# Second decoder layer's self-attention: input projection by 512-token groups with the expert sum on TensorE, output projection in two f16 parts

## What was changed

The input projection gets a function of its own. It works by pairs of 128-feature halves over one 512-token group, 20 pairs in all, with weights and activations each split into two f16 parts and three f16 products a term in place of one f32 product. The gated sum of expert rows goes to TensorE: ScalarE scales an identity matrix by each gate, and a matmul with it adds the gathered rows in PSUM. There are 20 gather buffers, four buffers for the upper and four for the lower half, and every store covers all 128 partitions; SyncE's queue stores the upper halves and ScalarE's queue the lower ones. The output projection is split into f16 parts in the same manner, its weights loaded in two transfers. The attention between them is the same.

```diff
+def project_halves(k, name, o_t, FC, wo):
+    nc = k.nc
+    NB = 3
+    CH = 2
+    TERMS = [(0, 0), (0, 1), (1, 0)]
+    with Phase(k, name) as ph:
+        tail = Tail(ph, None, None, None)
+        w = ph.sb("w", [P, FC, D])
+        wp = [ph.sb(f"w{i}", [P, FC, D], F16) for i in range(2)]
+        op = [ph.sb(f"o{i}", [P, NB, FC, GN], F16) for i in range(2)]
+        ph.sems_of("w_ld w_hi w_lo o_hi o_lo")
+        Y = [k.ps[:, b:b + 2, :].rearrange("p b (t d) -> p (b t) d", d=D) for b in (2, 6)]
+        tail.y_of = lambda g: Y[g % 2]
+        NC = FC // CH
+        half = FC // 2
+        with nc.Block() as block:
+            @block.sync
+            def _(sp):
+                for i in range(2):
+                    sp.dma_start(w[:, i * half:(i + 1) * half, :], wo[i * half * P:(i + 1) * half * P, :].rearrange("(c p) d -> p c d", p=P)).then_inc(ph.s["w_ld"], 16)
+            @block.tensor
+            def _(pe):
+                for g in range(NG):
+                    after(pe, ph.s["r_done"], max(g - 1, 0))
+                    pe.wait_ge(ph.s["o_lo"], NC * (g + 1))
+                    if g == 0:
+                        pe.wait_ge(ph.s["w_lo"], 2)
+                    for t in range(GT):
+                        steps = [(c, x, m) for c in range(FC) for x, m in TERMS]
+                        for n, (c, x, m) in enumerate(steps):
+                            ins = pe.matmul(Y[g % 2][:, t, :], op[x][:, g % NB, c, t * P:(t + 1) * P], wp[m][:, c, :], start=n == 0, stop=n == len(steps) - 1)
+                    ins.then_inc(ph.s["y_ready"], 1)
+                    if g:
+                        tail.tensor(pe, g - 1)
+                tail.tensor(pe, NG - 1)
+            @block.scalar
+            def _(act):
+                def upper(g):
+                    if g >= NB:
+                        act.wait_ge(ph.s["y_ready"], g - NB + 1)
+                    for i in range(NC):
+                        act.activation(op[0][:, g % NB, i * CH:(i + 1) * CH, :], o_t[:, i * CH:(i + 1) * CH, g * GN:(g + 1) * GN], ACT.Copy).then_inc(ph.s["o_hi"], 1)
+                def upper_weights():
+                    act.wait_ge(ph.s["w_ld"], 32)
+                    for i in range(2):
+                        act.activation(wp[0][:, i * half:(i + 1) * half, :], w[:, i * half:(i + 1) * half, :], ACT.Copy).then_inc(ph.s["w_hi"], 1)
...
+            @block.vector
+            def _(dve):
+                def lower(g):
+                    for i in range(NC):
+                        dve.wait_ge(ph.s["o_hi"], NC * g + i + 1)
+                        c = slice(i * CH, (i + 1) * CH)
+                        dve.tensor_tensor(op[1][:, g % NB, c, :], o_t[:, c, g * GN:(g + 1) * GN], op[0][:, g % NB, c, :], ALU.subtract).then_inc(ph.s["o_lo"], 1)
+                def lower_weights():
+                    for i in range(2):
+                        dve.wait_ge(ph.s["w_hi"], i + 1)
+                        c = slice(i * half, (i + 1) * half)
+                        dve.tensor_tensor(wp[1][:, c, :], w[:, c, :], wp[0][:, c, :], ALU.subtract).then_inc(ph.s["w_lo"], 1)
...
-def project_in(k, ph, jobs, loads, rope=None, split=False, ahead=None, early=None):
+def project_in(k, ph, jobs, loads, split=False, early=None):
...
+def rotary_projection(k, ph, combine, early, qt, kt, v_all, heads, kv_heads):
+    nc, a = k.nc, k.a
+    DH = 64
+    HF = DH // 2
+    FQ, FK = heads * DH, kv_heads * DH
+    QP = heads // 4
+    PAIRS = QP + kv_heads // 4
+    GS = 20
+    EACH = GT * K0
+    GATHERS = (6, 5, 5, 0, 0)
+    TERMS = [(0, 0), (0, 1), (1, 0)]
+    F = FQ + 2 * FK
+    w = ph.sb("w", [P, DC, F])
+    wp = [ph.sb(f"w{i}", [P, DC, F], F16) for i in range(2)]
+    cos, sin = ph.sb("cos", [P, T]), ph.sb("sin", [P, T])
+    yg, dg = ph.sb("yg", [P, GS, D]), ph.sb("dg", [P, EACH, P])
+    tmp = k.xtr.rearrange("p c n -> p (c n)").rearrange("p (i j n) -> p i j n", i=2, j=4)
+    st = ph.sb("st", [P, 2, 2, GN])
+    PB = 4
+    parts = [ph.sb(n, [P, PB, 2, GN], F16) for n in ("his", "los")]
+    xp = [ph.sb(f"x{i}", [P, 2, DC, GN], F16) for i in range(2)]
+    stats, mv = ph.sb("stats", [P, NT, 6]), ph.sb("mv", [P, NT, 2])
+    ve, sd, rs = (ph.sb(n, [P, NG, GT]) for n in ("ve", "sd", "rs"))
+    ph.sems_of("w_ld t_ld w_hi w_lo summed diag combined chain ve_ready sd_ready rs_ready xn_ready xn_turned x_hi x_lo jobs_done mults rotated hi_done lo_done "
+               "v_done v_moved storing")
+    g_ld = [ph.sem(f"g_ld{i}") for i in range(GS)]
+    stored = [[ph.sem(f"{n}_stored{i}") for i in range(PB)] for n in ("hi", "lo")]
+    s_ = ph.s
+    A = [k.ps[:, 2 * i:2 * i + 2, :] for i in range(2)]
+    C = k.ps[:, 4:6, :].rearrange("p b (t d) -> p (b t) d", d=D)
+    TP = k.ps[:, 4:6, :]
+    V = k.ps[:, 6:8, :].rearrange("p b (t d) -> p (b t) d", d=D)
+    w_flat = [v.rearrange("p c f -> p (c f)") for v in (w[:], wp[0][:], wp[1][:])]
+    NW = DC * F // 1024
+    pairs = [(g, p) for g in range(NG) for p in range(PAIRS)]
+    def store(eng, part, n):
+        g, p = pairs[n]
+        to, r0 = (qt, 4 * DH * p) if p < QP else (kt, 4 * DH * (p - QP))
+        rows = to["hl"[part]][r0:r0 + 4 * DH, g * GN:(g + 1) * GN].rearrange("(h two r) n -> two h r n", two=2, r=HF)
+        for half in range(2):
+            eng.dma_start(rows[half], parts[part][:, n % PB, half, :]).then_inc(stored[part][n % PB], 16)
+    def all_stored(eng, part, n):
+        for i in range(PB):
+            eng.wait_ge(stored[part][i], 32 * len(range(i, n, PB)))
+    with nc.Block() as block:
+        @block.sync
+        def _(sp):
+            for dst, src in ((w[:, :, 0:FQ], a["L1_attn_Wq"]), (w[:, :, FQ:FQ + FK], a["L1_attn_Wk"]), (w[:, :, FQ + FK:], a["L1_attn_Wv"])):
+                sp.dma_start(dst, weight_rows(src)).then_inc(s_["w_ld"], 16)
+            sp.dma_start(cos[:], a["c_cos"]).then_inc(s_["t_ld"], 16)
+            sp.dma_start(sin[:], a["c_sin"]).then_inc(s_["t_ld"], 16)
+            for n, (g, p) in enumerate(pairs):
+                if g == 2 and p == 1:
+                    all_stored(sp, 0, 2 * PAIRS)
+                    all_stored(sp, 1, 2 * PAIRS)
+                    early.queries(sp)
+                    early.keys(sp)
+                sp.wait_ge(s_["hi_done"], n + 1)
+                sp.sem_inc(s_["storing"], 1)
+                store(sp, 0, n)
+            all_stored(sp, 0, len(pairs))
+            all_stored(sp, 1, len(pairs))
+        @block.gpsimd
+        def _(pool):
+            def gather(i0, i1):
+                for i in range(i0, i1):
+                    t, j = divmod(i, K0)
+                    if i >= GS:
+                        pool.wait_ge(s_["combined"], (i - GS) // K0 + 1)
+                    pool.indirect_dma_start(yg[:, i % GS, :], None, combine.ys, bass.IndirectOffsetOnAxis(ap=combine.of_slot[:, t, j:j + 1], axis=0),
+                                            bounds_check=SLOTS0 - 1, oob_is_err=False).then_inc(g_ld[i % GS], 16)
+            gather(0, EACH)
+            for n, (g, p) in enumerate(pairs):
+                if g + 1 < NG:
+                    at = (g + 1) * EACH + sum(GATHERS[:p])
+                    gather(at, at + GATHERS[p])
+                pool.wait_ge(s_["mults"], n + 1)
+                if n >= 2:
+                    pool.wait_ge(s_["lo_done"], n - 1)
+                t = tmp[:, n % 2]
+                pool.tensor_tensor(st[:, n % 2, 0, :], t[:, 0, :], t[:, 2, :], ALU.subtract).then_inc(s_["rotated"], 1)
+                pool.tensor_tensor(st[:, n % 2, 1, :], t[:, 1, :], t[:, 3, :], ALU.add).then_inc(s_["rotated"], 1)
+                if g == 0 and p == PAIRS - 1:
+                    pool.wait_ge(s_["rotated"], 2 * n + 2)
+                    early.fill(pool)
+        @block.tensor
+        def _(pe):
+            def summed(t):
+                g = t // GT
+                if t % GT == 0:
+                    pe.wait_ge(s_["summed"], g + 1)
+                    if g:
+                        pe.wait_ge(s_["x_lo"], g)
+                pe.matmul(C[:, t % GT, :], k.ident[:], combine.acc[:, t, :], start=True, stop=False)
+                pe.wait_ge(s_["diag"], (t + 1) * K0)
+                for j in range(K0):
+                    i = t * K0 + j
+                    pe.wait_ge(g_ld[i % GS], 16 * (i // GS + 1))
+                    ins = pe.matmul(C[:, t % GT, :], dg[:, i % EACH, :], yg[:, i % GS, :], start=False, stop=j == K0 - 1)
+                ins.then_inc(s_["combined"], 1)
+            def columns(g):
+                pe.wait_ge(s_["xn_ready"], g + 1)
+                for c in range(DC):
+                    for j in range(GT):
+                        ins = pe.transpose(TP[:, c, j * P:(j + 1) * P], k.xr[:, g * GT + j, c * P:(c + 1) * P], k.ident[:])
+                ins.then_inc(s_["xn_turned"], 1)
+            def project(n):
+                g, p = pairs[n]
+                if p == 0:
+                    pe.wait_ge(s_["x_lo"], g + 1)
+                if n == 0:
+                    pe.wait_ge(s_["w_lo"], NW)
```

(195 more changed lines are left out.)

116 lines of the change are left out of this document (18 added, 98 removed).

## What the kernel has to compute

```python
out = yrows.reshape(-1, K, D).sum(axis=1)          # layer 0: K = 4 gated expert rows a token
out = out + silu(X @ sw1.T) * (X @ sw3.T) @ sw2.T
x = _layernorm(x + out)
...
q = (x @ Wq).reshape(B, T, 16, 64).transpose(0, 2, 1, 3)   # layer 1
k = (x @ Wk).reshape(B, T, 4, 64).transpose(0, 2, 1, 3)
v = (x @ Wv).reshape(B, T, 4, 64).transpose(0, 2, 1, 3)
q = _apply_rope(q, cos, sin)                       # x1*cos - x2*sin, x1*sin + x2*cos
k = _apply_rope(k, cos, sin)
att = softmax(where(tril, q @ k.T / 8, -inf))
y = (att @ v).transpose(0, 2, 1, 3).reshape(B, T, 1024)
x = _layernorm(x + y @ Wo)                         # Wo is 1024 x 256
```

## The kernel as it stood

| | |
|---|---|
| median of three runs | 3297.32 us (3291.88 to 3301.21) |
| the profiled execution's own time | 3301.9 us |
| its span | 3300.1 us |
| mean granted TensorE clock | 0.88 of full speed |
| busy over the span | PE 76%, PEld 43%, DVE 56%, ACT 43%, POOL 30% |
| granted clock, 1000 to 1050 us | 0.80 |
| granted clock, 1050 to 1100 us | 0.83 |
| granted clock, 1100 to 1160 us | 0.86 |
| granted clock, 1200 to 1650 us | 0.99 |

### Its profile

How to read it: one execution, slowest core, us unless ns; L and a number is a source line. 1 busy time by engine, 2 the same in 40 slices (tenths; PEclk the granted TensorE clock), 3 DMA queues, 4 the chain that set the end, 5 groups by cost and what they waited for, 6 DMA issues and landing times. The chain is left out here.

```text
span 3300.1 us, 43983 instructions
## 1 busy us (share of the span) xinstructions
PE 2515.7 (76%) x15362; PEld 1403.3 (43%) x15362; DVE 1860.6 (56%) x5005; ACT 1433.0 (43%) x2891; POOL 978.5 (30%) x802
## 2 busy tenths in 40 slices
PE   6978886696535778888885669887776788858977
PEld 3323333465422323333353255555444333346666
DVE  4476664566658655555523548334442577746678
ACT  4324442364321256666621514213511355537876
POOL 1045552136456366666612300000101110101300
PEclk9979998798877889999987879998687799978999
DMA  3211111530354321111001210111000422114023
GB/s 110 73 41 42 42 22 30 167 108 28 113 179 88 92 57 45 36 39 45 16 14 59 41 39 1 55 58 33 15 0 15 90 28 28 15 48 121 2 77 103
DMA packets 185739, 182.86 MB, mean 55 GB/s; under 512 B 55161, under 2 KB 152186, under 8 KB 184750
## 3 DMA queue, kind: packets, MB, share of 16 engines
q1 hardware_dynamic: 176110, 167.48, 17.9%
q0 software_dynamic: 9408, 12.56, 2.4%
HBM read 121.81 MB, written 61.59 MB: 56 GB/s over the span
## 5 line engine op out<-in xcount | busy, mean ns | idle before, releaser
L941 POOL TENSOR_TENSOR l1a_p_lo<-res,l1a_p_hi 128x1024 f16<-128x1024 f32 x192 | 311.7, 1641 | 177.6 <-ACT res L1182 177.6
L1191 ACT ACTIVATE l0a_probs<-ps 128x1024 f32<-128x1024 f32 (+1 forms) x192 | 145.6, 810 | 175.4 <-PE ps L1045 103.3
L1191 ACT ACTIVATE l3a_probs<-ps 128x1024 f32<-128x1024 f32 (+1 forms) x192 | 146.7, 808 | 142.0 <-PE ps L1045 114.9
L1181 ACT ACTIVATE l1a_p_hi<-ps 128x1024 f16<-128x1024 f32 x192 | 157.9, 823 | 113.5 <-PE ps L1045 83.5
L1042 PE MATMUL ps<-l1a_qs,l1a_ks 128*128 128x512 f16 (+3 forms) x768 | 166.9, 332 | 32.2 <-ACT res L1182 32.2
L1213 DVE CUSTOM_DVE_ANT_0 l1a_masked<-ps,l1a_wide_mask 128x128 bf16<-128x128 f32 (+3 forms) x256 | 117.9, 489 | 102.6 <-PE ps L1011 100.3
L1011 PE MATMUL ps<-l1a_ks,l1a_qs 128*128 128x512 f16 (+3 forms) x384 | 121.2, 344 | 62.3 <-DVE l1a_nmax L1216 33.1
L966 POOL TENSOR_TENSOR l0a_both<-l0a_probs 128x768 f32<-128x768 f32 (+2 forms) x96 | 154.5, 1631 | 46.3 <-PE ps L1083 46.1
L1182 ACT ACTIVATE res<-ps 128x1024 f32<-128x1024 f32 x192 | 158.5, 825 | 0.0
L1045 PE MATMUL ps<-mask_t,ident_b 128*128 128x128 bf16 x768 | 157.2, 225 | 0.0
L1213 DVE CUSTOM_DVE_ANT_0 l0a_masked<-ps,l0a_wide_mask 128x128 bf16<-128x128 f32 (+3 forms) x256 | 116.4, 488 | 67.7 <-PE ps L1011 67.0
(11 more groups left out here) (732 smaller groups left out, 6419.4 us busy)
## 6 DMA issues: line engine op xcount, KB each, us to landing
f_wf<-in_L_ffn_w_dram SPq DMA_DIRECT2D x16, 1024.0 KB
f_slots<-x0a_zeros SPq DMA_DIRECT2D x32, 256.0 KB, 3.5
f_xe<-f_slots SPq DMA_DIRECT2D x32, 256.0 KB, 2.9
f_ys<-f_y SPq DMA_DIRECT2D x32, 256.0 KB
l1a_qs<-l_q_h SPq DMA_DIRECT2D x64, 128.0 KB
d_wall<-in_L_ffn_W_dram SPq DMA_DIRECT2D x3, 2112.0 KB
l0a_qs<-l_q_h SPq DMA_DIRECT2D x32, 128.0 KB
l0a_ks<-l_k_h SPq DMA_DIRECT2D x16, 256.0 KB
```

Of the source, the lines that this page charges most:

```text
L941: pool.tensor_tensor(ph_lo[:, n % SLOTS, :, 0:w], probs[:, n % FULL, :, 0:w], ph_hi[:, n % SLOTS, :, 0:w], ALU.subtract).then_inc(s_["low_ ...
L1181: act.activation(ph_hi[:, n % SLOTS, :, 0:w], SB[n % 2][:, :, 0:w], ACT.Exp)
L1191: act.activation(probs[0:KR, n % SLOTS, 2 * pr:2 * pr + 2, 0:w], SB[x % 2][:, :, 0:w], ACT.Exp).then_inc(s_["exps"], 1)
```

## Timing with the edit

Change in run time: -0.44%.

The changed kernel takes 3287.2 us (median of 10 runs) and the kernel before 3301.55 us in the same runs: a ratio of 0.9956, with a 95% interval from 0.9935 to 0.9976. The kernel is faster, by 14 us where 55 were forecast. The spans of the two profiled executions, 3300.1 and 3286.1 us, differ by 14.0 us as well, so the two traces can be read against each other.

The account below looks back on a forecast made before the run. It took a loop through the stores to bound the input projection before; 981 + 3 x 33 + 28 + 5 = 1113 us, a gain of 46, plus 8 to 10 in the output projection, gave 3242 us, range 3215 to 3270.

Parts of the forecast that it names:

- What bounded the stage before: Input projection: no engine bounds it, a loop through the stores does; ScalarE stood 80.5 us waiting for lower halves.
- The start: Input projection: first projection matmul at 981 us instead of 999.14, after 16 gathers instead of 32.
- A group's period: Input projection: GpSimd sets three groups at 33 us each, from 16 gathers (20.5 us) and ten rotations (12 us).
- TensorE's own work: Input projection: 13 us a group for queries and keys, 22 with values, gated sums and transposes.
- The last group: Input projection: the last group takes 28 us, after three that GpSimd sets.
- The drain of the stores: End of the input projection: 5 us for the last stores, after the last group.
- The output projection: Output projection: 384 f16 matmuls take about 46 us against 58.0 for f32, start 4 us later; gain 8 to 10 us.
- The strongest way to slower: Both projections: TensorE stays at granted clock 0.50, for a time of about 3350 us; chance of slower 0.05.

## Review

### Why the prediction was wrong

The forecast was 3242 us, in a range from 3215 to 3270; the time was 3287.2. The side was right and the size was not: of 46 us forecast in the input projection 3.6 came. The main cause is the order in which GpSimd issues the gathers, together with TensorE's in-order wait for them. With the same 64 gathers through the same buffers issued earlier, the changed kernel took 3269.4 us instead of 3287.2, and the stage from the first projection matmul to the attention 161.4 us instead of 181.3. A smaller cause is the shape of the stores: with each cut into four transfers, and nothing else changed, the kernel took 3279.8 us.

- **What bounded the stage before: right in part.** The prediction read a loop through the stores, in which ScalarE waited 80.5 us for lower halves to land, and no engine as the limit. After the change ScalarE waits for no store there. But in the kernel before VectorE was busy for 28.4 of the 30 us from 1030 to 1060 us, and no run takes the stores' wait alone out of that kernel, so what it was worth there is not shown.
- **The start: right.** The first projection matmul was forecast for 981 us, from 16 gathers in place of 32, and came at 979.05.
- **A group's period: wrong, and the step that failed.** A group is 512 tokens, and its period runs from its first projection matmul to the next group's. The prediction took each engine's work for a group, found GpSimd's the largest at 33 us, and made that the period. The periods were 41.2, 48.2 and 47.8 us, 38 us more in sum than three times 33. Part is size: a gather took GpSimd 1.40 us and not 1.28, and each of the ten instructions of its rotations 1.50 us and not 1.2, which makes 37.4 us. The larger part is dependence: even the first period, with only ten gathers left in it, some 29 us of GpSimd's work at these prices, took 41.2 us. A group's projection goes in five pairs of feature halves, and TensorE's queue holds the gated sums of the next group between them. So the fourth pair waited for the twelfth gather, issued 20.6 us after the group's first one and landed 7.6 us after that; then 18.3 us of projections, norm and transposes followed, in which GpSimd had no gather to issue. The largest engine sum is a lower bound of a period, and it is the period only when the engines' queues let the work overlap. With the gathers of the later groups left out the period was 34.3 us and the kernel took 3252.8; with the same gathers issued earlier, the two periods that held sixteen of them were 42.5 and 40.4 us.
- **TensorE's own work: too small, without effect on the sum.** The prediction allowed 22 us a group. Even with the later gathers left out TensorE was busy for 27.2 us. The gated sums are part of it: their 20 f32 products a group took 8.6 us there. The price of 0.217 us for a 512-column matmul was a mean that mixed in narrower ones; twelve of them took 2.75 us without a wait ahead, 0.229 us each.
- **The last group: right.** 28 us were forecast from its first matmul to its last lower half, 28.6 measured. It has no gathers to issue.
- **The drain of the stores: wrong.** The prediction allowed 5 us for the last stores; it took 15.5, longer than the 9.1 of the kernel before. It counted fewer, wider transfers as a help. But the transfers ran at a flat 97 GB/s where the kernel before reached some 140. With each store cut into four transfers of 32 rows the drain fell to 8.0 us and the kernel took 3279.8 us. By the Trainium skill, page DMA: Bandwidth & Descriptors, section Why a DMA increments its semaphore by 16 and not by 1, the number of DMA engines that a transfer uses is the largest count up to 16 that divides the slowest dimension above size 1 of both sides. By that rule a destination of 4 x 32 rows gets four of them, and 32 rows get sixteen. The trace agrees for the four: 0.27 of 16 engines' time is 4.3 engines, and while stores to 128 rows in one dimension ran the rate rose above 300 GB/s. For 32 rows it does not show all sixteen at work: 0.47 of their time is 7.5 engines, at 127 GB/s.
- **The output projection: right.** 8 to 10 us were forecast; the stage got 9.4 us shorter, and with this part alone on the kernel before the time fell by 10.6 us. The prediction had counted the f32 matmuls as 256; the profile has two rows for each f32 product, so there are 128, each of 0.45 us. The forecast used their total and did not suffer.
- **The strongest way to slower: did not come.** It had TensorE at half clock throughout the stage, for about 3350 us; its own terms, 27 us at the end of the stage and 34 us in the output projection, make some 3358. The granted clock was 0.77 from 1000 to 1100 us, between the two levels of 0.5 and 1, and it was mostly the pairs right after a wait of TensorE that ran slower, in 4.0 to 5.2 us instead of 2.75. With the gathers left out only the first pair of a group did, at a granted 0.90. The same matmuls then fitted 34.3 us a group.
- **What was not forecast:** the stretch after the output projection gave back 3.4 us, 53.5 us against 50.1. Its first weights were waited for 1.5 us longer and the 32 rows of its f32 projection took 16.73 us instead of 15.48. With the output projection alone changed the stretch took 51.8 us. Why it is longer stays open, and stretches of unchanged code differ by 1.4 and 2.9 us between the two traces.

The terms close: a start 2 us sooner than forecast, 38 us lost in the periods, 0.6 in the last group and 10.5 in the drain make 47 us, the distance from the forecast end of the stage, 1113 us, to the attention's first score matmul at 1160.35. The prediction counted its gain of 46 us from 1159 us, but the same matmul ran at 1163.98 before. On that base the forecast end was a gain of 51, and 51 less 47 leaves about the 3.6 us measured.

Both edits at once, the gathers earlier and the stores cut in four, took 3262.3 us, so some 20 of the 45 us that the forecast missed remain. They fit the sizes: the three periods were still 117 us in sum where 99 were forecast, and the drain 8.0 where 5 were.

### What to carry to other kernels

A stage whose engines hand work around in a ring is not as long as its busiest engine. Walk one period through the queues: what each engine's next instruction waits for, and what stands ahead of that on the engine that must issue it. Loads that feed the next group belong ahead of the point where their engine would idle, as far as free buffers allow.

When a store is made wider, look at what becomes its outermost dimension. Here four transfers of 32 rows each beat one with an outermost dimension of four, on the same queues: the drain took 8.0 us instead of 15.5.

### What the runs showed of the hardware that was not expected

- Stores of 128 rows of 1 KB to a destination of four blocks of 32 rows held two queues together at 94 to 98 GB/s, with 0.27 of the DMA engines' time. While the same rows went to 128 rows in one dimension the rate rose above 300 GB/s in slices of 0.25 us, and with 32 rows a transfer it was 127 GB/s at 0.47. By the Trainium skill, page DMA: Bandwidth & Descriptors, section Rules for kernel authors, spreading transfers over several issuing engines saves issue time and gives no bandwidth. No run here shows that: two queues stayed at 97 GB/s, and the same stores were not run on one.
- The issue of stores took longer under this load: the last two on ScalarE's queue took 4.09 us and the last two on SyncE's 2.41 us, where two took 1.1 us earlier on either.
- A gathered tile of 128 rows landed 7.6 us after its issue began in the middle of the stage. At 1.40 us a gather that is an estimate of five to six gathers by which GpSimd's issue has to be ahead of TensorE's need.
